# A graph network on one core: x loaded tile by tile by SyncE, first node gathers behind computed store counts

### Which function is being tuned?

```python
dst = (12500 * uniform ** 2.0).astype(int32)    # then edges sorted by dst
# layer 0: passes 0 and 1
agg = segment_sum(x[src], dst);  h = relu(agg @ W_rel1.T + b_rel1 + x @ W_root1.T)
agg = segment_sum(h[src], dst);  x = layernorm(x + agg @ W_rel2.T + b_rel2 + h @ W_root2.T)
# layer 1: pass 2
h = x + segment_sum(x[src], dst);  h = relu(h @ W1 + b1) @ W2 + b2
x = layernorm(x + relu(batchnorm(h) * gamma + beta))
# layer 2: pass 3
xproj = einsum('ni,rio->rno', x, weight)
x = layernorm(x + segment_sum(xproj[etype, src], dst) + h_bias + x @ loop_weight)
# layer 3: passes 4 and 5
xk = einsum('ni,kio->nko', x, W)
msg = sum over 4 corners of basis * xk[src, idx]
agg = segment_max(msg, dst);  h = relu(agg + x @ root + bias)   # pass 5: the same on h
x = layernorm(x + agg + h @ root2 + bias2)
```

### What was edited?

X's load moves from ScalarE's queue (one large load and one for the last rows) to SyncE's, one tile of 128 rows in each round of pass 0's loop. VectorE computes, at the end of pass 0, how many groups of each parity must be stored for the rows of batches 0 and 1; GpSimd loads the four numbers into registers. From pass 1 on, batches 0 and 1 wait for these counts, and from batch 2 on for all. ScalarE stages the first two batches' end rows at the start of a pass, from pass 1 on. A wait of ScalarE on its own first flips goes.

```diff
                 for i in range(GP):
                     for k in range(2):
                         gather_group(i, k)
-                for k in range(2):
-                    pool.wait_ge(s_stored[k], 16 * GP * (c + 1))
+                if c == 0:
+                    for k in range(2):
+                        pool.wait_ge(s_stored[k], 16 * GP)
 
                 def gather_batch(i, k):
                     m = node_use(c, i)
+                    if c > 0 and i == 0:
+                        if MODE[c] == SUM:
+                            pool.wait_ge(s_turned[k], edge_use(c, GP))
+                        for l in range(2):
+                            pool.wait_ge(s_stored[l], needed[l][k] + 16 * GP * c)
+                    if c > 0 and (i, k) == (1, 0):
+                        for l in range(2):
+                            pool.wait_ge(s_stored[l], 16 * GP * (c + 1))
                     pool.wait_ge(s_end[k], m + 1)
                     wait_for(pool, s_pre[k], m)
                     pool.nop(nofuse=True)
...
                 for i in range(BP):
                     for k in range(2):
                         gather_batch(i, k)
+                if c == 0:
+                    pool.wait_ge(s_needed, 1)
+                    needed = [[pool.value_load(stores_needed[P - 1:P, l, b:b + 1], min_val=16, max_val=16 * GP)
+                               for b in range(2)] for l in range(2)]
 
 
         @block.sync
...
                     table_weights(c + 1)
                 for k in range(2):
                     load_keep(0, k)
+                if c == 0:
+                    sp.wait_ge(s_xpad, 1)
+                    sp.dma_start(x3d[0:LASTROWS, NT - 1, :], a["x"][(NT - 1) * P:N, :]).then_inc(s_x, 16)
                 with sp.Fori(1, GP) as i:
                     for k in range(2):
                         store_rows(i - 1, k)
                         load_keep(i, k)
+                    if c == 0:
+                        sp.dma_start(X[:, bass.ds((i - 1) * D, D)],
+                                     a["x"][bass.ds((i - 1) * P, P), :]).then_inc(s_x, 16)
                 for k in range(2):
                     store_rows(GP - 1, k)
                 for k in range(2):
...
                                ).then_inc(s_weights_in_ps[k], 1)
 
             take_flips(0)
-            act.wait_ge(s_flipped, len(CHUNKS))
             for k in range(2):
                 stage_rows(0, 0, k)
             for n in range(1, EARLY):
                 take_flips(n)
-
-            act.wait_ge(s_xpad, 1)
-            act.dma_start(x3d[:, 0:NT - 1, :], a["x"][0:(NT - 1) * P, :].rearrange("(t p) c -> p t c", p=P)).then_inc(s_x, 16)
-            act.dma_start(x3d[0:LASTROWS, NT - 1, :], a["x"][(NT - 1) * P:N, :]).then_inc(s_x, 16)
 
             for c in range(CONVS):
                 def take_back(i, k):
...
                     act.nop(nofuse=True)
                     nc.scalar.copy(root_t[0:D, :], root_t_ps).then_inc(s_root_tc, 1)
 
+                def stage_ends(i, k):
+
+                    m = node_use(c, i)
+                    wait_for(act, s_agg[k], 16 * BT * m)
+                    act.nop(nofuse=True)
+                    nc.scalar.copy(end_now[:, k, :], end_row[:, cols(i, k, BT)]).then_inc(s_end[k], 1)
+
                 if c > 0:
                     for k in range(2):
                         stage_rows(c, 0, k)
+                    for k in range(2):
+                        stage_ends(0, k)
                 if c in FOLDED:
                     if c == 3:
                         act.wait_ge(s_x2, BATCHES)
...
                         stage_weights(c, 0, k)
                 pairs(act, edge_step, c, GP, SETUP_PAIRS if c == 1 else 0)
                 take_back(GP - 1, 1)
-
-                def stage_ends(i, k):
-
-                    m = node_use(c, i)
-                    wait_for(act, s_agg[k], 16 * BT * m)
-                    act.nop(nofuse=True)
-                    nc.scalar.copy(end_now[:, k, :], end_row[:, cols(i, k, BT)]).then_inc(s_end[k], 1)
 
                 def deviation():
 
...
 
                 if c == 0:
                     act.wait_ge(s_found, 1)
-                    act.wait_ge(s_x, 32)
-                for k in range(2):
-                    stage_ends(0, k)
+                    act.wait_ge(s_x, 16 * NT)
+                if c == 0:
+                    for k in range(2):
+                        stage_ends(0, k)
                 if c in ALONG:
                     steps_along(act, along_step)
                 else:
...
                     find(V.tensor_tensor(cum[:, :], cum[:, :], scratch_ps[:, 0:NT], ALU.add))
                     find(V.tensor_scalar(cum[:, :], cum[:, :], 1.0, 0.0, ALU.subtract, ALU.max))
                     find(V.tensor_copy(end_row[:, :], cum[:, :]))
+                    last = cum[:, BT - 1:2 * BT:BT]
+                    find(V.memset(in_half[:, 0:1], 0.0))
+                    find(V.tensor_scalar(in_half[:, 1:3], last, float(HALF), None, ALU.is_ge))
+                    find(V.scalar_tensor_tensor(out=last_f[:, :], in0=in_half[:, 1:3], scalar=float(-HALF), in1=last,
+                                                op0=ALU.mult, op1=ALU.add))
+                    find(V.tensor_copy(last_i[:, :], last_f[:, :]))
+                    find(V.tensor_scalar(last_i[:, :], last_i[:, :], 9, None, ALU.logical_shift_right))
+                    find(V.tensor_tensor(last_f[:, :], in_half[:, 1:3], in_half[:, 0:2], ALU.subtract))
+                    find(V.tensor_scalar(cut_i[:, :], last_f[:, :], float(GROUPS - 1), None, ALU.mult))
+                    find(V.tensor_tensor(last_i[:, :], last_i[:, :], cut_i[:, :], ALU.max))
+                    for k in range(2):
+                        find(V.tensor_scalar(cut_i[:, :], last_i[:, :], 2 - k, None, ALU.add))
+                        find(V.tensor_scalar(cut_i[:, :], cut_i[:, :], 1, None, ALU.logical_shift_right))
+                        find(V.tensor_scalar(cut_i[:, :], cut_i[:, :], 4, None, ALU.logical_shift_left))
+                        find(V.tensor_scalar(stores_needed[:, k, :], cut_i[:, :], 16, None, ALU.max))
+                    dve.sem_inc(s_needed, 1)
                     find(V.tensor_scalar(nonempty[:, :], cnt[:, :], 0.0, None, ALU.is_gt))
                     find(V.tensor_scalar(tot[:, :], node_id[:, :], cut_dst[:, 0:1], None, ALU.is_equal))
                     find(V.scalar_tensor_tensor(out=straddle[:, :], in0=node_id[:, :], scalar=cut_dst[:, 1:2],
                                                 in1=tot[:, :], op0=ALU.is_equal, op1=ALU.mult))
                     find(V.tensor_scalar(straddle_max[:, :], straddle[:, :], 1.0, BIG, ALU.subtract, ALU.mult))
                     dve.sem_inc(s_found, 1)
-                    dve.wait_ge(s_x, 32)
+                    dve.wait_ge(s_x, 16 * NT)
 
                 def fix_aggregate(i, k):
 
```

More of the change, by code:

```diff
@@ L145, in build @@
         nonempty = sb("nonempty", [P, NT], F32)
+        in_half = sb("in_half", [P, 3], F32)
+        last_f = sb("last_f", [P, 2], F32)
+        last_i = sb("last_i", [P, 2], I32)
+        cut_i = sb("cut_i", [P, 2], I32)
+        stores_needed = sb("stores_needed", [P, 2, 2], I32)
         straddle = sb("straddle", [P, NT], F32)
@@ L279, in build @@
         s_carry = sem("carry_in")
+        s_needed = sem("stores_needed")
         s_end = pair("end_rows_staged")
```

### What does the profiler show before the change?

The page is one execution under the profiler, slowest core; times in us unless marked ns, Lnnn a source line. Parts: engine busy times, 40 slices in busy tenths (PEclk is TensorE's granted clock), DMA queues, the critical chain, the costliest instruction groups (busy, mean ns, idle before and its releaser), DMA issues. The chain is left out here.

```text
span 13269.2 us, 116821 instructions
## 1 busy us (share of the span) xinstructions
PE 5033.1 (38%) x28365; PEld 4319.5 (33%) x28365; DVE 3541.9 (27%) x4593; ACT 1660.3 (13%) x4543; POOL 9473.0 (71%) x9976
## 2 busy tenths in 40 slices
PE   2222223111113111111822222275556567565563
PEld 2222223111112111111511111165555555555553
DVE  3333333111113111111511111143333332333334
ACT  0000001000001000000500000050000124000010
POOL 6777777777776777777277777747777765777776
PEclk5555555555555555555755555588788888787876
DMA  3222222222222222222422222287777778777774
GB/s 85 65 65 65 65 65 53 64 65 65 65 65 57 63 65 65 65 65 64 167 63 65 65 64 65 65 310 219 218 218 220 217 224 297 219 220 217 219 219 137
DMA packets 1033427, 1638.86 MB, mean 124 GB/s; under 512 B 273671, under 2 KB 736169, under 8 KB 1033289
## 3 DMA queue, kind: packets, MB, share of 16 engines
q0 software_dynamic: 418944, 941.80, 28.2%
q1 hardware_dynamic: 611127, 692.50, 15.1%
q10 hardware_dynamic: 3218, 3.20, 0.1%
HBM read 1105.96 MB, written 530.65 MB: 123 GB/s over the span
## 5 line engine op out<-in xcount | busy, mean ns | idle before, releaser
L452 POOL DMA_INDIRECT arena<-knot_table,idx_now x3126 | 2958.9, 947 | 1134.4 <-issue 1057.9
L1213 DVE TENSOR_TENSOR_SCAN scanned<-keep,scanned,PS 128x512 f32<-128x512 bf16 x1170 | 1494.1, 1277 | 6327.4 <-PE PS L868 6295.6
L868 PE MATMUL PS<-ident,plain_rows 128*128 128x128 f32 x3136 | 851.7, 427 | 5977.3 <-DMA plain_rows<-x_table,idx_now 1607.8
L868 PEld LDWEIGHTS PS<-ident,plain_rows 128*128 128x128 f32 x3136 | 560.6, 217 | 6235.9 <-issue 6235.7
L874 PE MATMUL PS<-ident,arena 128*128 128x128 f32 x12544 | 2075.5, 343 | 1218.8 <-DVE arena L1196 1218.8
L874 PEld LDWEIGHTS PS<-ident,arena 128*128 128x128 f32 x12544 | 2012.5, 256 | 1270.4 <-issue 1270.4
L452 POOL DMA_INDIRECT plain_rows<-rel_table,idx_now x1563 | 1477.8, 946 | 685.5 <-issue 631.9
L452 POOL DMA_INDIRECT plain_rows<-h_table,idx_now x1563 | 1494.4, 956 | 511.5 <-issue 444.9
L452 POOL DMA_INDIRECT plain_rows<-in_x_dram,idx_now x1563 | 1480.4, 947 | 521.5 <-issue 442.6
L452 POOL DMA_INDIRECT plain_rows<-x_table,idx_now x1563 | 1476.2, 944 | 516.0 <-issue 444.6
L1196 DVE TENSOR_TENSOR arena<-arena,PS 128x512 f32<-128x512 f32 x1568 | 971.8, 681 | 2574.7 <-DMA arena<-knot_table,idx_now 2574.7
(11 more groups left out here) (153 smaller groups left out, 2593.1 us busy)
## 6 DMA issues: line engine op xcount, KB each, us to landing
scanned_rows<-turned_rows SPq DMA_DIRECT2D x1176, 256.0 KB, 2.1
knot_table<-arena SPq DMA_DIRECT2D x196, 800.0 KB, 4.5
keep<-keep_sum SPq DMA_DIRECT2D x1568, 64.0 KB
rel_table<-arena SPq DMA_DIRECT2D x98, 512.0 KB, 3.2
keep<-keep_max SPq DMA_DIRECT2D x784, 64.0 KB
arena<-knot_table,idx_now POOLq DMA_INDIRECT x3126
plain_rows<-in_x_dram,idx_now POOLq DMA_INDIRECT x1563
plain_rows<-h_table,idx_now POOLq DMA_INDIRECT x1563
```

Source lines behind the costliest of these rows:

```text
L452: pool.indirect_dma_start(into[:, t * width:(t + 1) * width], None, tables[c], bass.IndirectOffsetOnAxis(ap=idx_now[:, k, h, j:j + 1].bitc ...
L868: last = nc.tensor.transpose(turn_ps[k][:, j * P:(j + 1) * P], v[:, j, :], ident[:, :])
L1213: V.tensor_tensor_scan(scanned[:, k, :], keep[:, k, :], turn_ps[k], init, *ops).then_inc(s_scanned[k], 1)
```

### How fast was the old version?

| | |
|---|---|
| time, median of 3 | 13282.75 us (13278.18 to 13290.25) |
| profiled execution | 13270.91 us, span 13269.2 us |
| POOL (GpSimd) busy | 9473.0 us, 71% |
| PE (TensorE) busy | 5033.1 us, 38% |
| DVE (VectorE) busy | 3541.9 us, 27% |
| ACT (ScalarE) busy | 1660.3 us, 13% |
| L452 POOL, edge gathers of x | 1563, 947 ns each |
| L469 POOL, node gathers | 588, 993 ns each |

### What did the forecast say?

The prediction took GpSimd's chain of indirect gathers to bound the kernel where the change acts. Pass ends gain 48 us, pass 0 loses 4, loading x gains 10: net 54 us, so 13,229 us, range 13,203 to 13,256.

### What happened to the run time?

Run time stayed within half a per cent, down by 0.45%.

The changed kernel takes 13,227.54 us (13,209.2 to 13,229.5, six runs) against 13,281.08 us before (13,278.2 to 13,290.3, six runs): 53.5 us less, a ratio of 0.9955 with a 95% interval of 0.9945 to 0.9966. The profiled execution of the changed kernel is its shortest, 13,209.2 us with a span of 13,207.5 us, so the two profiles differ by 61.7 us and the medians by 53.5 us. The profiled execution of the kernel before (13,270.91 us) is shorter than its six as well. No trace covers the longer executions of either.

The account below looks back on a forecast made before the run.

Parts of the forecast that it names:

- the term of X's load: Start of pass 0: taking the padding wait and the large load's issue off ScalarE's queue gains 10 us.
- Passes 1 and 2: Ends of these sum passes, where gathers bound the node stage: a gain of about 9 us each.
- Passes 3 and 4: Ends of these passes, whose node stages build tables: only the earlier first batch gains, about 8 us each.
- Pass 5: End of the last pass: third batch's gathers start some 3 us after the first's old start, gaining about 14 us.
- The new limit: At pass ends, VectorE's first node step waits for the carry, about 2 us after the last store, not for gathers.
- The 16 chained VectorE steps: End of pass 0: tiny steps added on the path, at most 0.25 us each, lose 3 to 4 us.
- stall of 19 us: First 500 us: 371 edge gathers take 468 us from 13.15 us on, leaving about 19 us of stall.
- The fear that 97 loads on SyncE's queue: Pass 0: each load holds up keep loads and row stores by 0.6 us, costing 58 us; about 13,287 us.
- The sum: Whole kernel: 48 us from pass ends, less 4 in pass 0, plus 10 from loading x: net 54 us.

### Why was the prediction right, but for the term of X's load?

The main cause of the 53.5 us is that GpSimd no longer stands still at the end of the edge stages of passes 1 to 5: with the computed counts it gathers the first 14 node tiles of a pass while the last groups are still on their way to DRAM. This gives 50.7 us between the two profiles, the sum of those five node stages (1190.52 to 1139.82 us). With the early waits alone undone, so that the first batch waits for all stores again and everything else of the change stays in, GpSimd's waits for the last stores were back (63.4 us), these stages took 1190.12 us and the kernel 13,265.4 us, only 8.9 us below the kernel before, which took 13,274.25 us on the same chip. That is near the 10 us that X's load less the counts' cost gives (13.5 - 3.5). The size is known to some 8 us: with X's load alone moved, where the first batch waits for all stores too, the five stages took 1198.34 us, and with both batches early and the small VectorE steps moved behind the signal 1147.65 us.

- Passes 1 and 2 were forecast to gain about 9 us each, since there gathers bound the node stage and the idle time was about 10 us. They gained 9.7 and 10.3 us between the two profiles. For pass 2 that agreement is partly luck: profiles of kernels that do the same there differ by 6.1 us (351.75 to 357.87 us with the old waits) and by 4.9 us (341.42 and 346.30 us with the early gathers).
- Passes 3 and 4 were forecast at about 8 us each, from the earlier first batch alone, since their node stages build tables. They gained 8.6 and 7.0 us, and with only one batch ahead they kept all of that (250.63 and 253.65 us against 250.61 and 253.52). What counts there is when the first batch is ready, not how many gathers are done.
- Pass 5 was forecast at about 14 us and gained 15.1. The wait of 17.64 us before the first node gather became 0.30 us; the third batch's gathers start 21.9 us after the last edge gather ends instead of 35.9.
- The new limit was named rightly: VectorE's first node step waits for the carry, the row that is loaded after all stores. Its delay was forecast too short, at about 2 us after the last store. In pass 5 the step starts 2.98 us after the issue of the carry's load, and that load is issued 1.9 us after the issue of the last store ends. The Trainium skill, in "DMA: Bandwidth & Descriptors", section "Anatomy of one DMA — SWDGE (gpsimd) path", gives about 2.0 us of fixed cost, whatever the size, for a DMA that GpSimd issues, most of it the confirmation of the write. The trace's 2.98 us, for a load that SyncE issues, is longer, with 0.35 us of issue in it.
- The 16 chained VectorE steps in pass 0 were forecast to cost 3 to 4 us. The node stage of pass 0 grew by 3.5 us; with the steps moved behind the signal, GpSimd's gap fell from 14.57 to 11.63 us.
- The term for X's load was too small: 10 us forecast, 13.5 us in edge stage 0. The forecast took it as part of a stall of 19 us in the first 500 us and put it down to ScalarE's wait for X's padding and the issue of the large load. In the trace it is one gap of 13.54 us. The wait for the padding ended at 36.55 us, while GpSimd still had gathers to issue (the 16th began at 37.65 us), and the issue of the large load took 0.92 us; the long step was the issue of the second, small load, which held ScalarE for 13.48 us. The wait put both loads 4.62 us later, and what the gap would be without it no run shows. The rest of the 19 us is the first gathers themselves, up to 2.64 us each instead of 0.94; after the change they still take up to 2.26 us. With X's load alone moved, the kernel gained 11.7 us by the medians.
- The fear that 97 loads on SyncE's queue slow the loads of the scan's marks and the row stores of pass 0 did not come true: edge stage 0 became shorter by about the stall, 1991.10 to 1977.59 us.

The sum was 54 us, and the medians moved by 53.5. That they agree so closely is partly luck. The two profiled executions differ by 61.7 us (50.7 and 13.5 gained, 3.5 lost, 1.0 in the rest), 7.7 us more than the sum, of which 3.5 us are X's load and 2.7 us the five passes. The other executions of the changed kernel take 16 to 20 us more than its profiled one, those of the kernel before 7 to 19 us more than its own; where they spend it is open.

### What carries over to other kernels?

A wait for everything that a stage stores can be cut to what the first consumers read; the gain is at most about the idle gap at the boundary, and it is capped by the next thing that still waits for the whole (here the carry), so look at both for the size. When the next stage is bound by something other than the engine that was idle, only the readiness of its first piece counts. Keep large loads with many small rows off the queue of an engine that has to feed another one soon after, and hang new small steps behind the signal that others wait for, not before it.

### What was not expected of the hardware?

The issue of a small DMA held its engine for long: in ScalarE's queue the large load of X took 0.92 us to issue and the small one right behind it 13.48 us. The same small load, issued by SyncE in the changed kernel with no large load just before it, took 0.58 us. So its own size is not the reason; whether the large load ahead of it or ScalarE's queue is, no run tells apart.

The pace of the gathers differs between executions: a median of 1,249 ns from one to the next in pass 1 in the profiles of before, of after and of the kernel with the small steps moved behind the signal, and 1,251 to 1,252 ns in the other three (X's load alone moved, the early waits undone, one batch ahead). The page's mean shows it too, 949 ns for the gathers of `knot_table` with X's load alone moved, where the page after has 947:

```profile
L452 POOL DMA_INDIRECT arena<-knot_table,idx_now x3126 | 2967.7, 949 | 1135.6 <-issue 1059.7
```

Edge stages of passes 1 to 5 were about 5 us longer in those three, which is as much as some of the effects sought here. Each of the three is the longest execution of its kernel, 23 to 31 us above the median. That the pace also makes the spread of the executions without a trace is likely by this, but not shown.

TensorE's granted clock made no difference in pass 0. In the windows of the changed kernel and of the one with a single batch ahead (the third number from the end of a row is the clock) it is 1.00 and 0.53 in the first 500 us, the high level of 2.4 GHz and almost all the low one of 1.2 GHz:

```profile
0.00:500.00 500.00, 132.50 (x789) 109.40 (x789) 172.87 (x169) 43.38 (x111) 367.15 (x392) 1.00 0.30 75
```

```profile
0.00:500.00 500.00, 132.06 (x789) 108.94 (x789) 172.84 (x169) 43.36 (x111) 366.86 (x392) 0.53 0.31 75
```

In the kernel whose first batch waits for all stores again it is 1.00 up to the end of that stage, with one batch ahead 0.50 from 500 us on; yet edge stage 0 took 1982.74 and 1982.73 us in these two. GpSimd's gathers set the pace there.
